# Small steps between the stages of a vision tower on Trainium2: a layer norm inside an attention's loop, and routing counts and tables made another way

**Profiler page.** The page is one execution under the profiler, slowest core; times in us unless marked ns, Lnnn a source line. Parts: engine busy times, 40 slices in busy tenths (PEclk is TensorE's granted clock), DMA queues, the critical chain, the costliest instruction groups (busy, mean ns, idle before and its releaser), DMA issues. The chain is left out here.

```text
span 1097.2 us, 20300 instructions
## 1 busy us (share of the span) xinstructions
PE 980.2 (89%) x7536; PEld 647.9 (59%) x7536; DVE 392.3 (36%) x1047; ACT 666.2 (61%) x1226; POOL 299.3 (27%) x351
## 2 busy tenths in 40 slices
PE   8878759778999999999999999885269999999997
PEld 8345435342344444444444445654159999999996
DVE  2556958561011211321212121475732222222233
ACT  0475838578888888888888885482123334443332
POOL 0111753231133320000000000000465665565531
PEclk9898969899999999999999999698569999999999
DMA  9000008989755555555555530105479999999985
GB/s 347 25 1 1 1 10 318 315 332 183 145 120 127 120 116 117 123 124 120 121 120 116 116 87 2 30 1 171 150 237 321 326 322 326 331 323 327 321 255 130
DMA packets 76350, 185.90 MB, mean 169 GB/s; under 512 B 15784, under 2 KB 34632, under 8 KB 75992
## 3 DMA queue, kind: packets, MB, share of 16 engines
q1 hardware_dynamic: 64012, 169.95, 52.3%
q0 software_dynamic: 11808, 14.39, 6.4%
q10 hardware_dynamic: 432, 0.26, 0.1%
HBM read 148.87 MB, written 35.69 MB: 168 GB/s over the span
## 5 line engine op out<-in xcount | busy, mean ns | idle before, releaser
L1230 ACT ACTIVATE sle_H<-sle_hp 128x1024 f32<-128x1024 f32 x384 | 367.4, 1024 | 58.5 <-PE sle_hp L1153 58.4
L1718 ACT ACTIVATE ext_H<-ext_hp,ext_bias 128x128 f32<-128x128 f32 x378 | 104.1, 398 | 162.5 <-issue 159.0
L1170 PE MATMUL sle_up<-sle_H,sle_cw 128*32 128x512 f32 (+1 forms) x2048 | 192.4, 494 | 0.0
L1660 PE MATMUL ext_yp<-rmoe_w,ext_H 128*128 128x192 f32 x756 | 133.5, 326 | 1.1 <-issue 0.6
L1262 DVE STREAM_TRANSPOSE sle_UT<-sle_up 128x256 f32<-128x256 f32 x64 | 37.3, 583 | 269.4 <-PE sle_up L1170 269.4
L1816 POOL DMA_INDIRECT sum<-ext_y,ext_yi x61 | 97.1, 1591 | 94.7 <-DVE ext_gate L1740 49.6
L1660 PEld LDWEIGHTS ext_yp<-rmoe_w,ext_H 128*128 128x128 f32 x756 | 121.5, 190 | 1.5 <-issue 1.5
L1133 POOL COPY sle_cw<-keep_CT 128x128 f32<-128x128 f32 x64 | 18.6, 292 | 359.5 <-PE sle_up L1170 359.5
L1153 PE MATMUL sle_hp<-keep_G,keep_dT 99*128 99x512 bf16 (+1 forms) x512 | 102.5, 334 | 11.1 <-PEq L920 6.8
L1170 PEld LDWEIGHTS sle_up<-sle_H,sle_cw 128*32 128x32 f32 x2048 | 53.6, 109 | 87.1 <-issue 73.6
L1153 PE MATMUL sle_hp<-sle_G,sle_dT 99*128 99x512 bf16 (+1 forms) x512 | 99.9, 327 | 1.2 <-ACT sle_H L1230 1.1
(11 more groups left out here) (275 smaller groups left out, 1203.0 us busy)
## 6 DMA issues: line engine op xcount, KB each, us to landing
rmoe_w<-W SPq DMA_DIRECT2D x126, 576.0 KB, 5.8
pieces<-hid_gp SPq DMA_DIRECT2D x16, 1152.0 KB, 4.9
keep_G<-pieces SPq DMA_DIRECT2D x32, 288.0 KB, 4.1
sle_G<-pieces SPq DMA_DIRECT2D x32, 288.0 KB, 4.0
pieces<-hid_gp SPq DMA_DIRECT2D x8, 768.0 KB, 5.6
keep_G<-pieces SPq DMA_DIRECT2D x32, 192.0 KB, 4.1
sle_G<-pieces SPq DMA_DIRECT2D x32, 192.0 KB, 4.0
keep_CT<-xT SPq DMA_DIRECT2D x6, 512.0 KB, 6.7
```

Of the source, the lines that this page charges most:

```text
L1170: mm = pe.matmul(to[32 * e:32 * e + 32], cw[:, p, 2 * e + grp, :], H[:, p, h:h + width], start=(p == 0 and grp == 0), stop=(p == 1 and grp ...
L1230: act.activation(H[:, p, WIDTH * k:WIDTH * (k + 1)], hp[k % DEEP][:].rearrange("p a c -> p (a c)"), ACT.Gelu_apprx_tanh).then_inc(gelu_don ...
L1660: mm = pe.matmul(yp[:, 0:D], H[:, q, c, :], rt.w2[:, w, c, :], start=(c == 0), stop=(c == HC - 1))
L1718: act.activation(H[:, q, c, :], hp[q][:, c % 2, (c // 2) * P:(c // 2 + 1) * P], ACT.Gelu, bias=bias[:, q, c:c + 1]).then_inc(gelu_done, 1)
```

**Starting point.**

| what | value |
|---|---|
| median of 3 runs | 1096.89 us |
| the profiled execution | 1098.95 us, span 1097.2 us |
| PE busy | 980.2 us (89%) |
| ACT busy | 666.2 us (61%) |
| DVE busy | 392.3 us (36%) |
| POOL busy | 299.3 us (27%) |

**Computes.**

```python
h = tok(x)                                    # patches @ W + b + pos
h = h + attention0(layernorm(h))              # 12 heads, 16 tokens of an image
h = h + soft_slots(layernorm(h))              # 4 experts x 256 slots, each image by itself
h = h + attention1(layernorm(h))              # 6 heads, causal, rope, low-rank q, k, v
h = h + routed(layernorm(h))                  # 4 groups x 8 experts

def soft_slots(x):                            # x: 64, 16, 192
    logits = einsum('bnd,esd->bnes', x, phi)
    dispatch = softmax(logits, axis=1)        # over the 16 tokens
    combine = softmax(over all 1024 slots)
    slots = einsum('bnd,bnes->besd', x, dispatch)
    y = gelu(slots @ w1 + b1) @ w2 + b2
    return einsum('besd,bnes->bnd', y, combine)

def routed(x):                                # x: 1024, 192
    ggate, gidx = softmax(top2(x @ Wg + bg))          # 2 of 4 groups
    egate, eidx = softmax(top2((x @ Wge + bge)[gidx]))  # 2 of 8 experts in each
    comb = weights ggate * egate at expert gidx * 8 + eidx
    h = gelu(einsum('nd,edm->nem', x, W1) + b1)       # erf form
    return einsum('ne,ned->nd', comb, einsum('nem,emd->ned', h, W2) + b2)
```

**Change tried.**

- In the slot weights GpSimd makes the last sum as well, VectorE keeps the reciprocal, and the last tile of Dn is summed, inverted and multiplied on VectorE alone.
- The loads of the second attention's weights are issued at the start of the hidden pieces. The semaphores of ended stages are cleared there by GpSimd, without a barrier of its own.
- At the end of the slot experts tile 6 is turned after the last down products and the first low-rank products.
- The third layer norm and the logits become part of the second attention's block: moments behind each tile's last addition, the normalisation and the copies of the turned tiles shared by VectorE and ScalarE, logits by TensorE, biases added by VectorE straight into val. The throwaway products of that layer norm are gone. SP's loads and zero stores for the routed experts go there too.
- Counts of picks per expert come from eight products with a single column, one after the other into one bank; the sums of the earlier tiles from seven products with a broadcast right side; the base of each expert from one product. Gates are made on GpSimd.
- The tables are made by VectorE alone, pick by pick, three instructions each in bf16, and TensorE's 32 products wait for one pick each.
- GpSimd issues the first nine gathers at the end of the routing's block; the shares are made by VectorE during the last tiles.
- The buffers of the routed experts are laid out ahead of the second attention.

```diff
-  def retire(nc):
-
-    nc.clear_and_free_semaphores(Scope.ended)
-    nc.all_engine_barrier()
-    Scope.ended = []
+  def retire(nc, ended):
...
+      for dst, src in rt.loads:
+        sp.dma_start(dst, src).then_inc(rt.const_in, 16)
+      sp.wait_ge(zeroed, 1)
+      for rows in rt.sums:
+        sp.dma_start(rows.rearrange("(i p) d -> p i d", p=P), rt.zero[:].unsqueeze(1).to_broadcast([P, TILES + 1, D])).then_inc(rt.zero_out, 16)
...
+      sp.wait_ge(xn_dve, TILES // 2)
+      sp.wait_ge(xn_act, TILES // 2)
+      sp.dma_start(by_lane[:, :, 0:D], g.xn[:, :, 0:D]).then_inc(rt.xn_out, 16)
+      sp.dma_start(by_lane[:, :, D:D + KQ], g.xn[:, :, P:D]).then_inc(rt.xn_out, 16)
+      sp.wait_ge(rt.const_in, 16 * len(rt.loads))
...
+      pool.memset(rt.zero[:], 0.0).then_inc(zeroed, 1)
+      pool.memset(rt.ones[:], 1.0).then_inc(rt.filled, 1)
...
+      pool.tensor_copy(rt.lane[:], rt.lane32[:]).then_inc(rt.filled, 1)
+      pool.tensor_copy(rt.tile_first[:], rt.tile32[:]).then_inc(rt.filled, 1)
...
+      for i in range(TILES):
+        pe.wait_ge(*((xn_act, i // 2 + 1) if i % 2 else (xn_dve, i // 2 + 1)))
+        for k in range(NKD):
+          to = (i % 2 * NKD + k) * P
+          tr = pe.transpose(turns[i // 2][0:KD, to:to + P], g.xn[:, i, k * KD:(k + 1) * KD], g.ident[:])
+        tr.then_inc(xT_ready, 1)
+      pe.wait_ge(rt.const_in, 16 * len(rt.loads))
+      for i in range(TILES):
...
+        for k in range(NKD):
+          mm = pe.matmul(lgp[:, i, :], g.xnT[:, k, i * P:(i + 1) * P], rt.wg[:, k, :], start=(k == 0), stop=(k == NKD - 1))
+      mm.then_inc(lg_ready, 1)
...
+        if u == TILES - 2:
+          act.activation(warm[:], g.ident[:, 0:1], ACT.Sqrt)
...
+      act.wait_ge(ve_ready, 1)
+      act.activation(sd[:], ve[:], ACT.Sqrt).then_inc(sd_ready, 1)
+      act.wait_ge(nmr_ready, 1)
+      for i in range(1, TILES, 2):
+        act.activation(g.xn[:, i, 0:D], g.h[:, i, :], ACT.Identity, bias=nmr[:, i:i + 1], scale=r[:, i:i + 1]).then_inc(xn_act, 1)
+      for j in PAIRS_ACT:
+        act.wait_ge(xT_ready, 2 * j + 2)
...
+      def moments(u):
+        dve.wait_ge(h_done, u + 1)
+        dve.bn_stats(stats[:, u, :], g.h[:, u, :]).then_inc(stats_ready, 1)
+        dve.wait_ge(stats_ready, u + 1)
+        dve.bn_aggr(mv[:, u, :], stats[:, u, :]).then_inc(mv_ready, 1)
...
+        if u == TILES - 1:
+          moments(0)
+          moments(1)
         leave_transposed(u)
         if u >= 2:
...
+      for u in range(2, TILES - 2):
+        moments(u)
       finish(TILES - 2)
+      moments(TILES - 2)
       finish(TILES - 1)
-      dve.wait_ge(h_done, TILES)
+      moments(TILES - 1)
+      dve.wait_ge(mv_ready, TILES)
+      dve.tensor_scalar(ve[:], mv[:, :, 1], EPS, None, ALU.add).then_inc(ve_ready, 1)
...
+      c.after(dve.reciprocal(r[:], sd[:]))
+      c.after(dve.tensor_tensor(sq[:], r[:], r[:], ALU.mult))
...
+      dve.scalar_tensor_tensor(nmr[:], mv[:, :, 0], -1.0, r[:], ALU.mult, ALU.mult).then_inc(nmr_ready, 1)
+      for i in range(0, TILES, 2):
+        dve.tensor_scalar(g.xn[:, i, 0:D], g.h[:, i, :], mv[:, i, 0:1], r[:, i:i + 1], ALU.subtract, ALU.mult).then_inc(xn_dve, 1)
+      for j in range(TILES // 2):
+        if j not in PAIRS_ACT:
...
+      dve.tensor_tensor(rt.val[:, 0:GROUPS].rearrange("p (i g) e -> p i (g e)", g=G1), lgp[:, :, G1:], every(rt.bg[:, G1:]), ALU.add
+               ).then_inc(rt.val_ready, 1)
+      dve.tensor_tensor(rt.val[:, GROUPS:, 0:G1], lgp[:, :, 0:G1], every(rt.bg[:, 0:G1]), ALU.add).then_inc(rt.val_ready, 1)
...
-        dve.wait_ge(eighth_done, i + 1)
+        dve.wait_ge(sum_done, i + 1)
...
-        c.after(dve.tensor_tensor(dsum[:, i % 2], part[:, i % 2, :, :, 0], part[:, i % 2, :, :, 1], ALU.add))
-        dve.reciprocal(dsum[:, i % 2], dsum[:, i % 2]).then_inc(dsum_ready, 1)
+        dve.reciprocal(dsum[:, i % 2], part[:, i % 2, :, :, 0]).then_inc(dsum_ready, 1)
...
-      for i in range(TILES - 2, TILES):
-        inverse(i)
+      inverse(TILES - 2)
+      last = TILES - 1
...
+      c.after(dve.tensor_reduce(total, each, AX.X, ALU.add))
+      dve.reciprocal(total, total).then_inc(dsum_ready, 1)
+      dve.wait_ge(dsum_ready, last + 1)
+      c.after(dve.tensor_tensor(each, each, spread(total), ALU.mult))
...
+        pool.wait_ge(eighth_done, i + 1)
+        pool.tensor_tensor(sums[:, :, :, 0], sums[:, :, :, 0], sums[:, :, :, 1], ALU.add).then_inc(sum_done, 1)
...
-      for i in range(TILES):
+      for i in range(TILES - 1):
...
-      normalize(TILES - 1)
-      pool.wait_ge(dn_done, TILES)
+      normalize(TILES - 2)
+      pool.wait_ge(dn_done, TILES - 1)
...
+  ended, Scope.ended = Scope.ended, []
...
+    Scope.retire(nc, ended)
...
       sp.dma_start(b1f[:, 0, :], b1).then_inc(b_in, 16)
+      for dst, src in w.loads:
+        sp.dma_start(dst, src).then_inc(w.w_in, 16)
       sp.wait_ge(b_done, 1)
       sp.dma_start(b_dram.rearrange("k (p c) -> p k c", p=P), bp[:]).then_inc(g_out, 16)
...
-        if m == FIRST_TURN // 2:
-          for dst, src in w.loads:
-            sp.dma_start(dst, src).then_inc(w.w_in, 16)
...
-      for i in range(TILES - 1):
+      for i in range(TILES - 2):
         turn_rows(i)
       down((TILES - 1) % 2, IMAGES // 2, range(BLOCKS))
       pe.wait_ge(xnT_done, NKD * 2)
       w.to_low(pe, g, 0, hp[2][:, 1], low_ready)
       w.to_low_v(pe, g, 0, hp[0][:, 0], low_ready)
+      turn_rows(TILES - 2)
       turn_rows(TILES - 1)
...
-      leave_turned(TILES - 2, 1)
       act.wait_ge(low_ready, 1)
...
+      leave_turned(TILES - 2, 1)
       leave_turned(TILES - 1, 1)
...
-      for n in range(0, TILES * TOPK, quarter):
-        pool.wait_ge(tile_ready, n // quarter + 1)
-        pool.tensor_tensor(row_in[:, n:n + quarter, 0], in_tile[:, n:n + quarter],
-                 row_tile[:, n:n + quarter].unsqueeze(2).to_broadcast([P, quarter, MOE_TILES]), ALU.mult
-                 ).then_inc(row_in_ready, 1)
...
-      pool.tensor_tensor(shares, mask[:], rt.gate[:].rearrange("p i k -> p k i").unsqueeze(3).to_broadcast([P, TOPK, TILES, EXPERTS]),
-               ALU.mult).then_inc(share_step, 1)
...
-      pool.tensor_tensor(shares[:, 0:2], shares[:, 0:2], shares[:, 2:4], ALU.add).then_inc(share_step, 1)
...
-      pool.tensor_tensor(rt.share[:], shares[:, 0], shares[:, 1], ALU.add).then_inc(share_step, 1)
...
+      pool.wait_ge(share_ready, 2)
+      for n in range(2):
+        pool.tensor_tensor(part[:, n], took[:, n, GROUPS:, 0:G1].unsqueeze(1).to_broadcast([P, 2, TILES, G1]),
+                 share[:, :, 0:GROUPS].rearrange("p b (i g) -> p b i g", g=G1), ALU.mult).then_inc(part_ready, 1)
...
+      for n in range(2):
+        pool.tensor_tensor(rt.gate[:, :, 2 * n:2 * n + 2].rearrange("p i b -> p b i"), part[:, n, :, :, 0],
+                 share[:, n, GROUPS:].unsqueeze(1).to_broadcast([P, 2, TILES]), ALU.mult).then_inc(gate_ready, 1)
+      pool.wait_ge(rt.xn_out, 32)
+      pool.wait_ge(gate_out, 16)
+      for t in range(rt.XS):
+        gather(pool, rt, t)
...
-      pe.matmul(ps_pos[:, 0:TILES * EXPERTS], tri[:], sel[:].rearrange("p i e -> p (i e)"), start=True, stop=False)
-      pe.matmul(ps_pos[:, 0:TILES * EXPERTS], ones[:], cum[:, 0:TILES, :].rearrange("p i e -> p (i e)"), start=False, stop=True)
-      pe.matmul(ps_cnt[:, 0:EXPERTS], ones[:], cum[:, TILES, :], start=True, stop=True).then_inc(pos_ready, 1)
+        mm = pe.matmul(ps_cnt[0:EXPERTS, 0:1], sel[:, i, :], rt.ones[:, 0:1], start=(i == 0), stop=(i == TILES - 1))
...
+      flat = sel[:].rearrange("p i e -> p (i e)")
+      pe.matmul(ps_pos[:, 0:TILES * EXPERTS], rt.tri[:], flat, start=True, stop=False)
+      for i in range(1, TILES):
+        mm = pe.matmul(ps_pos[:, i * EXPERTS:TILES * EXPERTS], rt.ones[:],
+               sel[:, i - 1, :].unsqueeze(1).to_broadcast([P, TILES - i, EXPERTS]), start=False, stop=(i == TILES - 1))
+      mm.then_inc(pos_ready, 1)
+      pe.wait_ge(below_ready, 1)
+      pe.matmul(ps_base[:, 0:2 * EXPERTS], rt.ones[0:EXPERTS, :], below[:].rearrange("p a e -> p (a e)"), start=True, stop=True
+           ).then_inc(base_ready, 1)
...
+      for n in range(PICKS):
+        pe.wait_ge(pick_ready, n + 1)
+        mm = pe.matmul(ps_row[:, 0:2 * MOE_TILES], in_lane[:, n, :], row_in[:, n].rearrange("p a t -> p (a t)"), start=(n == 0), stop=(n == PICKS - 1))
...
-      for n in range(0, TILES * TOPK, quarter):
-        act.wait_ge(tile_ready, n // quarter + 1)
-        act.activation(row_in[:, n:n + quarter, 1], in_tile[:, n:n + quarter], ACT.Copy, scale=row_lane[:]).then_inc(lane_in_ready, 1)
...
-      for i in range(TILES):
-        op = dve.tensor_tensor(cum[:, i + 1, :], cum[:, i, :], sel[:, i, :], ALU.add)
-        if i < TILES - 1:
-          c.after(op)
-      op.then_inc(sel_ready, 1)
+      dve.tensor_tensor(split(sel[:]), experts(both), groups(both), ALU.mult).then_inc(sel_ready, 1)
...
+      dve.wait_ge(cnt_ready, 1)
+      c.after(dve.tensor_copy(cnt[:], ps_cnt[0:EXPERTS, 0:1]))
```

(41 more changed lines are left out.)

399 lines of the change are left out of this document (189 added, 210 removed).

**Estimate beforehand.** Two TensorE-bound expert stages hold two thirds of the span and stay; gains lie in the slot weights' tail, the attention passage and the routing chain. Terms sum to -9.1 us from the 1096.89 us median: 1087.8 us, range 1082 to 1093.

**Outcome.** Change in run time: -0.74%.

The changed kernel takes 1089.94 us (median of 20 runs, 1077.99 to 1093.87) against 1094.88 us for the kernel before, run beside it: ratio 0.9926, interval 0.9901 to 0.9952. The ratio is worked out from the single times; the two medians alone, 4.9 us apart, would give 0.9955. The forecast was 1087.8 us. The profiled execution took 1089.55 us with a span of 1087.7 us, 9.4 us less than the profiled execution of the kernel before.

What follows compares the result with a forecast made beforehand.

Steps and rivals of the forecast that it cites:

- first rival: Second attention's start: TensorE's clock falls to the lower level after all, sum -4.1, 1092.8 us; chance 0.25.
- Slot weights: Slot weights: ScalarE loses two waits, last exponentials 2.6 us earlier, tail 3.0 shorter: -5.6 us; -3.0 if the reciprocal is held.
- Loads: Second attention's weight loads, moved to the start of the hidden pieces: through before the first store of pieces, 0 us.
- End of the slot experts and semaphores: Down products ahead of tile 6's turns, -2.6 us; clearing semaphores taken out of the passage, -1.4 us.
- TensorE's clock: Second attention's start: clock stays at 2.4 GHz, first scores 5.0 us earlier; bounds 0 and -6.
- Third layer norm and logits: Between second attention and routing: earlier normalised tile, turns and logits at the lower clock, -2.3 us; bounds -8 and -1.5.
- Counts: Routing, first maximum to owners' row: TensorE products at the lower clock, 18.6 instead of 20.5 us, -2.0; bounds -4 and +1.
- Tables: Routing tables pick by pick on VectorE: 0.57 us a pick, 18.2 us in all, +6.6; bounds -2 and +18.
- Both rivals: Table instructions: pointers cost nothing, 0.30 us a pick, 1079.2 us, chance 0.13; or 0.31 us each, 1104.4 us, chance 0.07.
- Slot numbers: Slot numbers up to the first gather: GpSimd idle, gather issued from the same block, 1.8 instead of 5.4 us, -3.6.
- Gathers: Nine gathers ahead of the barrier: all engines wait 11.2 + 0.5 us, first expert after 14.4 us, +6.8; bounds +5.5 and +8.
- The start (+3.9) and the routed experts (-2.0): Stages up to the slot weights and the routed experts: taken as unchanged, 0 us each.

Runs made afterwards that it cites:

- e3: The changed kernel with the slot weights put back as in the kernel before; median 1089.86 us, ratio 0.9919 to the kernel before.
- e1: The changed kernel with the loads of the second attention's weights put back to image 4 of the slot experts; median 1086.11 us, ratio 0.9912.
- e0: The changed kernel run again with no edit, as the measure for its variants; median 1089.15 us, ratio 0.9908 to the kernel before.
- e4: The changed kernel with 14 throwaway TensorE products in the passage to the second attention; median 1082.16 us, ratio 0.9852 to the kernel before.
- e9: e8 without the 14 throwaway products in the passage to the second attention; median 1077.21 us, ratio 0.9798, run beside e8.
- e10: The changed kernel with a spare VectorE table instruction in picks 8 to 31, with no, one or two pointer scalars; 1093.26 us, a single time.
- e2: The changed kernel with two gathers ahead of the barrier and seven behind it, instead of nine ahead; median 1083.2 us, ratio 0.987.
- e8: The changed kernel with two gathers before the barrier, tables in quarters, throwaway products in the passage (14) and before the third layer norm's turns (20); 1067.25 us, ratio 0.9723.
- e11: e8 with 44 more throwaway TensorE products at the start of the routing, ahead of the counts; median 1073.82 us, ratio 0.9768.

**Why the forecast was right, and where its steps were not.**

The time was right, and partly by chance: two steps failed by 5 to 7 us each, and the failures cancel. The sign of the first rival, 0.50 at the attention's start, is what this profile shows; its 1092.8 us lie 2.9 us from the measured median, the forecast's 1087.8 us 2.1, so the time alone cannot tell the two apart.

*Slot weights*: right, -6.2 for -5.6. The reciprocal was not held, ScalarE lost the two waits, and the stage went back to 59.47 us when undone alone (e3). GpSimd sets the pace as said, with 4.78 us a tile where 4.9 was reckoned. Counted from the stage's start the last exponentials came 3.8 us earlier and not 2.6, the tail got shorter by 2.4 us and not 3.0.

*Loads*: the step that priced them at nothing failed. It asked only what they would meet at their new place, and not what they had held up at the old one: the first pieces of the slot experts, 3.21 us of TensorE's wait and 1.7 us of lower clock behind it. In all -5.0, of which 4.6 came back when the loads were put back (e1). The wait stood in the trace of the kernel before.

*End of the slot experts and semaphores*: right, -4.1 for -4.0.

*TensorE's clock*: this step failed. "I take it that the clock stays at 2.4 GHz" went by one idle of 2.37 us that had left it fast. In the profile after it fell: +2.3 instead of -5.0, worse even than the rival's 0, since the lower level held from the first product to the last and not, as before, for the middle part alone. The size was right where the clock stayed (-5.4 in e0 and e1). What was missed is that the stretch has no single length: a bare passage gives 15.1 us in two profiles of ten and 22.6 to 22.8 in eight, where the forecast gave the lower level 0.25. The Trainium skill (TensorE: Matmul & The Clock Gate, Part 1: The HAM clock gate) says that one kernel's count of slow products at its start varies from run to run, and calls the cost under 1% of a typical span. Here a spread of that size stands in the middle of the kernel: one program, 22.79 or 15.11 us, 7.7 us or 0.7% of this span. Why a given execution gets the one or the other no row here shows; the filler speaks for something in the passage ahead (e4, e9).

*Third layer norm and logits*: mechanism right, size off: -4.35 for -2.3. The clock was taken as low for the whole of it and was 0.76 on average. Where it was low for nearly all, the stage took 14.15 us (-1.25), 1 us more than the forecast reckoned for that case.

*Counts*: -3.3 for -2.0. From the first count product to the end of the base product it took 5.7 us (753.56 to 759.29), not 6.7; the level was the lower one for nearly all of it, as taken.

*Tables*: +5.0 for +6.6. A pick takes 0.515 us, not 0.57. e10 gives the terms: 0.083 us an instruction and 0.061 a pointer, against the forecast's 0.07 and 0.065. 3 x 0.083 + 4 x 0.061 = 0.49, so what was too large is the 0.10 us added for the data. Both rivals fall: pointers are not free (0.30 a pick), and no instruction paid 0.31 us. The Trainium skill's formula (VectorE: DVE Perf Modes, The TRN2 errata) gives an estimate of 0.077 us for 63 bf16 elements and is near the 0.083 us from start to start of the instruction with constants; it has no term for the 0.061 us of a pointer, and mostly by that missing term came out near 8 us for a stage of 17.

*Slot numbers*: -2.8 for -3.6; the stage took 2.66 us and not 1.8.

*Gathers*: mechanism right, size off: +8.65 for +6.8. The step "11.2 + 0.5" took an ordinary barrier. This one waits for the ninth gather's rows to land, 1.8 us after GpSimd's part of it, and took 2.5 us in all (2.2 in e2). The first gather to the end of the ninth took 11.2 us, as forecast.

*The start (+3.9) and the routed experts (-2.0)* were taken as unchanged. The first is clock in code that the change leaves alone, as e0 shows. In the second the clock was low for 3.0 us after the first expert product where it was 5.3 before, and all nine gathers had landed; how much each gives was not tried.

So of the difference between -9.1 and -9.4: clock at the attention +7.3, start +3.9, gathers +1.85, slot numbers +0.8; loads -5.0, logits -2.05, experts -2.0, tables -1.6, counts -1.3, and four small ones of -2.2 together.

**What to carry to other kernels.**

When a transfer is moved, price the place that it leaves as well as the one that it enters: look in the trace for whoever waits behind it on its queue today. Where a stretch of small TensorE products follows a passage with gaps, reckon with both clock levels and with a chance for each, and if 7 us hang on it, try a few products that nobody reads ahead of it, over many executions; check in the profile that the filler ends before the work that it covers. Tables built by one short instruction for each pick cost the count of instructions and pointer scalars, so fold eight picks into one wide compare, and put only so many gathers ahead of a barrier as the first consumers need, since the barrier waits for the last one's rows to land.

**What the runs showed of the hardware.**

- One program, the same 161 products: 11.76 us busy at a granted clock of 1.00, 21.76 at 0.50. Once low at the first products, the level stayed so to the end of the stretch, though TensorE was busy 21.76 of its 22.79 us; eight profiles of the changed kernel and its variants show it so.
- A barrier behind an indirect gather of GpSimd waits for the gather's rows to land: TensorE's first product came 0.70 us after the landing in eight profiles with nine gathers, 0.41 in two with two, and 2.2 to 2.75 us after GpSimd's part of the gather. An ordinary barrier took 0.5 us.
- A pointer scalar costs VectorE 0.06 us, three quarters of the whole instruction on 63 bf16 elements with constants (0.083 us); GpSimd takes 0.57 us for such an instruction with two pointers, 0.64 while VectorE works beside it, and does not hold VectorE by it.
- A 128x128 f32 product that nobody reads is two records in the trace and takes 0.23 us at 1.00 (4.63 us for 20 in e8); the 44 of e11, in part at 0.50, took 11.56 us.
